# Row maxima of attention scores: one reduce over two PSUM banks split into two, each with its own count

### Which function is being tuned?

```
q, k, v = (src @ W + b).reshape(B, T, 16, 8)        # for Wq, Wk, Wv
scores  = einsum('bqhd,bkhd->bhqk', q, k) * 8 ** -0.5
probs   = softmax(scores, axis=-1)                  # over the 512 keys
attn    = einsum('bhqk,bkhd->bqhd', probs, v)
```

### Which lines change?

Each of the two maximum products counts by itself on the semaphore of filled banks, and each waits for the reduce that last read its own bank. VectorE runs two reduces of 512 elements per pair, one per bank, each with its own wait and its own count. The other users of the two counts are doubled to match. The values are the same.

```diff
@@ TensorE @@
                     elif kind == "max":
                         if i % STEPS == 0:
                             pe.wait_ge(S[f"b_in{i // STEPS}"], upto(stage, 128, 128))
-                        pe.wait_ge(S["row_max"], upto(stage, PAIRS, i))
                         j, t, g2 = i // 8, i // 2 % TILES, 1 - i % 2
                         for x in range(2):
+                            pe.wait_ge(S["row_max"], upto(stage, 2 * PAIRS, 2 * i - 1 + x))
                             r = slice(32 * (2 * g2 + x), 32 * (2 * g2 + x) + SPLIT_ROWS)
-                            mm = nc.tensor.matmul(psum[:, MAX + x, :], bq[r, j, cut(t)], bk[r, j, :], start=True, stop=True)
-                        mm.then_inc(S["max_filled"], 1)
+                            nc.tensor.matmul(psum[:, MAX + x, :], bq[r, j, cut(t)], bk[r, j, :], start=True,
+                                             stop=True).then_inc(S["max_filled"], 1)
                     elif kind == "mT":
-                        pe.wait_ge(S["row_max"], upto(stage, PAIRS, STEPS * (i + 1)))
+                        pe.wait_ge(S["row_max"], upto(stage, 2 * PAIRS, 2 * STEPS * (i + 1)))
@@ VectorE @@
                     elif kind == "max":
                         j, t, g2 = i // 8, i // 2 % TILES, 1 - i % 2
-                        dve.wait_ge(S["max_filled"], upto(stage, PAIRS, i + 1))
                         at = 8 * (j // 2) + 4 * g2 + j % 2
-                        nc.vector.tensor_reduce(row_max[:, t, at:at + 3:2], psum[:, MAX:MAX + 2, :], AX.X,
-                                                ALU.max).then_inc(S["row_max"], 1)
+                        for x in range(2):
+                            dve.wait_ge(S["max_filled"], upto(stage, 2 * PAIRS, 2 * i + 1 + x))
+                            nc.vector.tensor_reduce(row_max[:, t, at + 2 * x:at + 2 * x + 1], psum[:, MAX + x, :], AX.X,
+                                                    ALU.max).then_inc(S["row_max"], 1)
```

More of the change, by code:

```diff
@@ L1020, in rounds @@
                             if w:
-                                sp.wait_ge(S["max_filled"], upto(stage, PAIRS, -STEPS))
+                                sp.wait_ge(S["max_filled"], upto(stage, 2 * PAIRS, -2 * STEPS))
                             for g in reversed(range(ROWG)):
@@ L1029, in rounds @@
                         else:
-                            sp.wait_ge(S["max_filled"], upto(stage, PAIRS, 0))
+                            sp.wait_ge(S["max_filled"], upto(stage, 2 * PAIRS, 0))
                         for w, dst in enumerate((bq, bk)):
```

### What does the profiler show before the change?

How to read it: one execution, slowest core, us unless ns; L and a number is a source line. 1 busy time by engine, 2 the same in 40 slices (tenths; PEclk the granted TensorE clock), 3 DMA queues, 4 the chain that set the end, 5 groups by cost and what they waited for, 6 DMA issues and landing times. The chain is left out here.

```text
span 2848.0 us, 45288 instructions
## 1 busy us (share of the span) xinstructions
PE 2449.7 (86%) x14654; PEld 1706.2 (60%) x14654; DVE 1950.3 (68%) x3710; ACT 1341.5 (47%) x1914; POOL 590.4 (21%) x630
## 2 busy tenths in 40 slices
PE   3999999999999418999889988899888989997486
PEld 3788888888888316654545555555455555553475
DVE  3788888888888212666777777777777877661365
ACT  1444444444444011265666656656566665554242
POOL 0111121121120000112122221222212222121266
PEclk9999999999999668999999999999999999998698
DMA  2112112112111133322343233432344322310562
GB/s 78 38 41 78 44 41 77 44 41 73 48 41 56 47 128 104 109 66 84 112 128 91 82 102 116 129 89 77 100 123 126 92 81 75 82 38 19 187 203 85
DMA packets 158734, 240.07 MB, mean 84 GB/s; under 512 B 21080, under 2 KB 116905, under 8 KB 150064
## 3 DMA queue, kind: packets, MB, share of 16 engines
q1 hardware_dynamic: 153136, 226.23, 26.2%
q0 software_dynamic: 5504, 12.63, 1.2%
HBM read 145.38 MB, written 94.95 MB: 84 GB/s over the span
## 5 line engine op out<-in xcount | busy, mean ns | idle before, releaser
L1499 DVE TENSOR_REDUCE c_row_max<-b_psum 128x2 f32<-128x1024 f32 x512 | 624.8, 1220 | 288.9 <-PE b_psum L1213 286.3
L1348 ACT ACTIVATE c_prob<-b_psum 128x1024 f32<-128x1024 f32 x512 | 525.7, 1027 | 378.6 <-PE b_psum L1231 373.0
L1231 PE MATMUL b_psum<-c_cq,c_ck 25*128 25x512 f32 x1024 | 264.1, 512 | 76.6 <-ACT c_prob L1348 72.9
L1213 PE MATMUL b_psum<-c_bk,c_bq 24*128 24x512 f32 x1024 | 265.3, 513 | 63.3 <-DVE c_row_max L1499 56.8
L1241 PE MATMUL b_psum<-c_prob,c_v_aug 128*32 128x512 f32 x2048 | 288.6, 637 | 0.1
L1231 PEld LDWEIGHTS b_psum<-c_cq,c_ck 25*128 25x128 f32 x1024 | 97.4, 187 | 256.3 <-ACT c_prob L1348 149.5
L315 PE MATMUL a_psum<-a_yT_hi,a_w_hi 128*128 128x512 f32 x512 | 206.2, 403 | 7.1 <-issue 4.7
L315 PE MATMUL a_psum<-a_yT_lo,a_w_hi 128*128 128x512 f32 x512 | 203.0, 396 | 0.0
L315 PE MATMUL a_psum<-a_yT_hi,a_w_lo 128*128 128x512 f32 x512 | 203.0, 396 | 0.0
L1103 PE MATMUL b_psum<-c_g_hi,b_f_hi 128*128 128x512 f32 x256 | 114.8, 448 | 66.5 <-DMA c_g_lo<-g_scratch 64.5
L464 DVE TENSOR_TENSOR_SCAN a_st_sb<-a_decay,a_kv_sb 128x512 f32<-128x512 f32 x128 | 157.4, 1230 | 4.4
(11 more groups left out here) (302 smaller groups left out, 5607.4 us busy)
## 6 DMA issues: line engine op xcount, KB each, us to landing
g_scratch<-a_g_hi SPq DMA_DIRECT2D x16, 1024.0 KB, 4.0
g_scratch<-a_g_lo SPq DMA_DIRECT2D x16, 1024.0 KB, 6.9
c_g_hi<-g_scratch SPq DMA_DIRECT2D x16, 1024.0 KB, 6.9
c_g_lo<-g_scratch SPq DMA_DIRECT2D x16, 1024.0 KB, 9.0
stack_scratch<-c_qk_hi SPq DMA_DIRECT2D x256, 64.0 KB, 1.6
d_wt<-expert_scratch SPq DMA_DIRECT2D x19, 834.0 KB, 6.2
c_bq<-stack_scratch SPq DMA_DIRECT2D x128, 96.0 KB
c_bk<-stack_scratch SPq DMA_DIRECT2D x128, 96.0 KB
```

The costliest lines, as they stand in the source:

```text
L1213: mm = nc.tensor.matmul(psum[:, MAX + x, :], bq[r, j, cut(t)], bk[r, j, :], start=True, stop=True)
L1231: mm = nc.tensor.matmul(psum[:, SCORE + x, :], ck[r, j, cut(kb)], cq[r, j, :], start=True, stop=True)
L1348: nc.scalar.activation(prob[:, i % 4, :, :], psum[:, SCORE:SCORE + 2, :], ACT.Exp, scale=DH1 ** -0.5).then_inc(S["exp"], 1)
L1499: nc.vector.tensor_reduce(row_max[:, t, at:at + 3:2], psum[:, MAX:MAX + 2, :], AX.X, ALU.max).then_inc(S["row_max"], 1)
```

### How long did it take before?

| what | value |
|---|---|
| time, median of 3 runs | 2840.47 us (2833.76 to 2849.42) |
| profiled execution, own time | 2849.79 us |
| profiled execution, span | 2848.0 us |
| TensorE busy (matmuls) | 2449.7 us, 86% |
| VectorE busy | 1950.3 us, 68% |
| ScalarE busy | 1341.5 us, 47% |
| row maximum reduces | 512, 624.8 us, mean 1220 ns |
| maximum products (matmuls) | 1024, 265.3 us, mean 513 ns |
| maximum products' weight loads that waited for a reduce | 98 waits, 87.6 us |
| exponentials of the scores | 512, 525.7 us, mean 1027 ns |

### What did the forecast say?

TensorE, working in order, was taken to set the pace, busy 1208.6 of 1346.0 us in the looped part. From 2840 us, less 25 for early refill, plus 7 for longer reduces: 2822 us, 8 in 10 between 2792 and 2852.

### Faster or slower?

The kernel now needs 0.66% more time.

The kernel got slower. Its median over 12 runs is 2859.38 us, against 2839.86 us for 12 runs of the kernel before: ratio 1.0066, 95% interval 1.0047 to 1.0086, or +19.5 us. One run of each kernel fell in a slower state (2967.96 us before, 3670.88 us after) and is left out of the ratio. Their mean granted clocks go the same way: 0.935 in the trace before and 0.940 in the trace after, while at the median of the runs it is 0.940 before (the 56 runs that were taken beside the experiments) and 0.936 after (the 11 of the ratio). What the traces do show is where a sequence got longer.

What follows compares the result with a forecast made beforehand.

Steps and rivals of the forecast that it cites:

- The gain of 25 us from refilling one bank early: Row maxima: bank 0 refills while bank 1 is reduced, saving about 0.2 us a pair in 8 of 32 pairs, 16 sequences.
- The second reduce's cost of 0.07 us a pair: On VectorE, two 512-element reduces take about 1.29 us against 1.22 us for one; 36 us of VectorE on 512 pairs.
- That this reaches TensorE about 98 times, for 7 us: The longer reduces reach TensorE only where the second product still waits for the second reduce: about 98 times, 7 us.
- That the second product cannot pass before the second reduce ends: At maximum products, stalls from a late VectorE keep their length, as TensorE must await the second reduce; no separate size given.
- The way to the other side: Reduces 0.2 us longer delay TensorE wherever VectorE is late, some 170 pairs: about 2870 us; slower by over 0.5%, chance 0.12.

### Why was the prediction wrong?

The prediction was 2822 us, faster by 18 us; the kernel took 2859.38 us, slower by 19.5 us.

**Main cause.** By estimate, about 8 of the 19.5 us are work on TensorE's path: two reduces of 512 elements take 1.288 us where one of 1024 took 1.224 us, and where TensorE is held for them, everything behind the second product moves back by some 0.06 us. With unread products put into TensorE's waits, which keep its clock up, a median sequence is 88.64 us in place of 88.13 us, and there are 16. The rest, about 11 us, goes with TensorE's granted clock, which is 0.936 at the median of the runs after and 0.940 before. Over 56 runs of the kernel before, a mean clock lower by 0.001 went with 2.5 us more, so 0.004 is worth some 10 us, by estimate. The clock drops to 1.2 GHz during the last eight steps of a sequence, where TensorE waits for exponentials and reduces. Where this takes in step 31, the step takes over 5 us in place of 3.6 us: in 2 of 12 sequences in the trace before, in 4 of 12 after. In 3 of the 12 after, and in none before, it also took in steps 2 and 3, for some 1.4 us each time. That this part is not a price of the instructions is shown by adding work: with 19 unread products a sequence, the kernel before takes 2832.7 us and the changed one 2832.5 us. The 8 us are hidden there by the clock, which is 0.956 and 0.960. Likewise, giving each product its own count and wait and keeping the one reduce cost 32 us (2871.79 us), and with the unread products no more than the kernel before with them (2831.94 us). The Trainium skill's page "Perfetto Trace Analysis", section "Matmul Optimizations", says that the engine scales its power with its utilization and that matmuls should run back to back; the traces agree (mean clock 0.74 to 0.92 in steps 24 to 31 without the unread products, 1.00 in undisturbed sequences with them).

**The gain of 25 us from refilling one bank early** was the step that failed first. The first product was to refill its bank while the other bank was still being reduced. The prediction assumed some 8 of 32 steps in which the chain of products and reduce sets the length, from one stretch where maximum products started 1.81 us apart and scores 1.61 us. But it is the score that sets such a step: step 23 takes 1.62 us before and after. A maximum product that starts later within a step costs nothing until the next score has to wait for it. The early refill is worth something elsewhere: with the unread products, the split reduces with one wait and one count per pair give a median sequence of 89.00 us, and with the early refill and its separate counts 88.64 us, so 0.36 us a sequence or 6 us in all, most of it in step 26 (3.59 to 3.36 us).

**The second reduce's cost of 0.07 us a pair** was right (1.288 less 1.224 us, 0.064 us measured). The Trainium skill's page "Perfetto Trace Analysis", section "Optimizing Scalar/DVE Operations", puts some 125 ns of overhead on each VectorE instruction that reads PSUM; the estimate from that is 0.125 us a pair. The traces show half of it; the second reduce starts 0.607 us after the first, which takes 0.691 us.

**That this reaches TensorE about 98 times, for 7 us,** was a term sized too small. The 98 waits were those in which weight loads sat idle. By the starts in the trace before, 276 of 480 pairs have their products start within 0.3 us of the end of the reduce ahead of them. This suggests that TensorE was held in many of them while, by the record, it was still finishing earlier matmuls. With the unread products, the split reduces without the early refill cost 0.87 us a median sequence (89.00 against 88.13 us), 14 us in all. With 6 us in place of 25 and 14 us in place of 7, the prediction's own sum would have been 2848 us; the other 11 us are the clock.

**That the second product cannot pass before the second reduce ends** was right, and it is why the early first product won so little: in step 17 (medians of 12 sequences) it started 0.08 us earlier against the score (0.084 us behind it in place of 0.167), the second product 0.055 us later, just behind the second reduce, and the step became 0.04 us longer. In the shortest of these waits the separate wait itself adds to it: in step 5, with 480 of 512 columns reduced, both reduces end 0.02 us before the first product starts, the second product still starts 0.11 us after the first, and the step is as long as with the whole change.

**The way to the other side** was named (a longer pair of reduces that delays TensorE), with a price of 0.2 us on 170 pairs. The price was 0.064 us, and the steps in which TensorE was held came to 8 us net of the early refill, not to the 30 us of that estimate. What no part of the prediction had was the clock: the trace before showed a mean of 0.95 in the looped stretch, and the cost sits mainly in a few steps of each sequence where TensorE has no slack.

**What stays open.** Why the clock is lower after the change than before, and lower still with the two reduces but one wait and one count per pair (step 31 at 1.2 GHz in 12 of 12 sequences), was not settled: changes of 0.1 to 0.5 us a sequence moved it either way. Each trace is one execution, and that of the kernel before had a lower clock than its median, that of the changed kernel a higher one. So the split of the 19.5 us into 8 and 11 is an estimate, from the step lengths and from the clocks of the runs. The mean clock is not the whole account: for the separate counts alone, 0.9335 against 0.940 at the median is worth some 16 of their 32 us at 2.5 us for each 0.001, and where in the sequence it drops counts as well.

### What carries over to other kernels?

Splitting an instruction so that its buffers can be refilled one by one pays only where the refill is what the next step waits for; look first at which chain sets the distance between successive steps, and whether the in-order engine still has to pass the last of the parts. Where a mean clock of 0.95 hides stretches at 1.2 GHz, compare the step lengths at equal clock before a per cent is put down to an edit: work that is put into TensorE's waits, in both versions, takes much of the clock out of the comparison, and the mean clock of each run shows what is left of it.

### What had not been expected of the hardware

Spare work made the kernel faster: 19 products of 512 columns a sequence that nobody reads, and the kernel before went from 2839.53 to 2832.7 us (ratio 0.9969, 0.9945 to 0.9992). And a change that adds next to nothing to the steps at full clock (a count and a wait for each product, with the one reduce kept: 0.1 us over steps 0 to 23 of a sequence of 89.5 us) cost 32 us, while taking 0.066 us off every reduce of the kernel before (1154 ns in place of 1220 ns) won nothing (ratio 1.0).
